# Node products bank by bank over the round, later marks, and a running sum spread over the rounds in a graph kernel's count stage

## What was changed

The node products of a unit are issued bank by bank within each group of four rows instead of row by row, and are spread over half windows 1 to 23 instead of 5 to 23. PE signals when a bank is complete; DVE adds the three banks at windows 1, 2 and 3 of the next round instead of all three at window 3. The marks of the side group, and all that follows them, move to later windows. The running sum's ten steps go between POOL's scatters, one in every third round from round 26.

```diff
+                bank_made = sem("bank_made", ctx)
...
-                SHIFT = 5
+                SHIFT = 1
...
-                PICK_AT = 2
-                MOVE_AT = 4
-                NUMBER_AT = 5
-                MIX_AT = 8
-                SUM_AT = 13
-                MIX_KEPT_AT = 3
-                VAL_KEPT_AT = 6
+                PICK_AT = 6
+                MOVE_AT = 8
+                NUMBER_AT = 9
+                MIX_AT = 14
+                SUM_AT = 18
+                MIX_KEPT_AT = 6
+                VAL_KEPT_AT = 8
+                ADD_AT = (1, 2, 3)
...
+                    def scan_step(n):
+                        old, new, d = scan[n % 2], scan[1 - n % 2], 1 << n
+                        if n == 0:
+                            link(pool.tensor_copy(count_f[:, :], sched[:, 1, :]))
+                            link(pool.tensor_copy(old[:, :], sched[:, 1, :]))
+                        link(pool.tensor_tensor(new[:, d:], old[:, d:], old[:, 0:NG - d], ALU.add))
+                        link(pool.tensor_copy(new[:, 0:d], old[:, 0:d]))
+                        if n == SCANS - 1:
+                            link(pool.tensor_tensor(count_f[:, :], new[:, :], count_f[:, :], ALU.subtract))
+                            link(pool.tensor_copy(sched[:, 2, :], count_f[:, :]))
+                            link(pool.tensor_copy(extra_total[:, :], new[:, NG - 1:NG]))
+
+                    SCAN_FROM = 2 * LAG
...
                     for r in range(SG):
+                        if r >= SCAN_FROM and (r - SCAN_FROM) % 3 == 0 and (r - SCAN_FROM) // 3 < SCANS:
+                            scan_step((r - SCAN_FROM) // 3)
...
-                    link(pool.tensor_copy(count_f[:, :], sched[:, 1, :]))
-                    link(pool.tensor_copy(scan[0][:, :], sched[:, 1, :]))
-                    for n in range(SCANS):
...
                         if c == 2:
                             last.then_inc(unit_made, 1)
+                        elif i == ROUND - 1:
+                            last.then_inc(bank_made, 1)
...
-                                        unit(u, seg, k // 3, k % 3, sb_index, tail)
+                                        rows, bank = k // (3 * READ) * READ, k // READ % 3
+                                        unit(u, seg, rows + k % READ, bank, sb_index, tail)
...
-                    def add_out(u, seg, later, tail):
-                        for c in range(3):
-                            if c == 0:
-                                dve.wait_ge(unit_made, u * ROUND + ROUND)
-                                dve.sem_inc(turn, 1)
...
+                    def add_out(u, seg, c, later, tail):
+                        if c < 2:
+                            dve.wait_ge(bank_made, u * 2 + (c + 1))
+                        else:
+                            dve.wait_ge(unit_made, u * ROUND + ROUND)
+                        dve.sem_inc(turn, 1)
...
-                            if i == 3 and u is not None:
-                                add_out(u, seg, sb_index > 0, tail)
+                            if i in ADD_AT and u is not None:
+                                add_out(u, seg, ADD_AT.index(i), sb_index > 0, tail)
```

More of the change, by code:

```diff
@@ L840, in due @@
                         return i * GW_STEP // ROUND + (LAG + (k - 1) * FOLD if k else 0) + 1
-                    assert due(NS - 1, ROUND - 1) < SG
+                    def scan_step(n):
[10 more added lines that the diff above has]
+                    SCAN_FROM = 2 * LAG
+                    assert due(NS - 1, ROUND - 1) < SG and SCAN_FROM + 3 * SCANS < SG
                     for r in range(SG):
+                        if r >= SCAN_FROM and (r - SCAN_FROM) % 3 == 0 and (r - SCAN_FROM) // 3 < SCANS:
+                            scan_step((r - SCAN_FROM) // 3)
                         for k in range(NS):
@@ L1078, in copy_keys @@
                         dve.tensor_copy(code_now[:, to], key_w[:, at]).then_inc(keys_copied, 1)
-                    def add_out(u, seg, later, tail):
-                        for c in range(3):
-                            if c == 0:
-                                dve.wait_ge(unit_made, u * ROUND + ROUND)
-                                dve.sem_inc(turn, 1)
[L1085 to L1092, removed]
+                    def add_out(u, seg, c, later, tail):
[4 more added lines that the diff above has]
+                        dve.sem_inc(turn, 1)
+                        at = out_acc[:, bass.ds(seg * BLKS + 3 * c, 3), :]
+                        if later:
+                            dve.wait_ge(out_added, u * 3 + (c + 1 - 3 * FOLD))
+                        made = (a_ps if tail == 2 else out_ps)[:, c, 0:3 * OUT_F].rearrange("p (b f) -> p b f", b=3)
+                        if later:
+                            dve.tensor_tensor(at, at, made, ALU.add).then_inc(out_added, 1)
+                        else:
+                            dve.tensor_copy(at, made).then_inc(out_added, 1)
                     def pick_same(e):
```

## The program it belongs to

```python
h = jnp.maximum(_layernorm(x, axis=-1), 0.0)
deg = jnp.bincount(src, length=n)
norm = deg_inv_sqrt[src] * deg_inv_sqrt[dst]
agg = jax.ops.segment_sum(norm[:, None] * h[dst], src, num_segments=n)
x = x + relu(agg @ W.T + b)
...
# second layer: an MLP with three matrices over every edge,
# its messages averaged per dst node and added to x
```

## The kernel as it stood

| what | value |
|---|---|
| runs, us | 7336.42, 7316.84, 7318.23 (median 7318.23) |
| profiled execution, us | 7319.84, span 7318.0 |
| mean granted TensorE clock over the span | 0.835 of 2.4 GHz |
| count stage | from about 508 to 2232 us |

### Profiler output for the unedited kernel

One profiled execution on the slowest core, in us unless ns is written; L12 is line 12 of the kernel. 1 busy time (PEld: TensorE's weight loads), 2 busy tenths in 40 slices (PEclk: granted clock), 3 DMA queues, 4 the chain that ended last, 5 costly groups with the idle time before them and its releaser, 6 DMA issues. The chain is left out here.

```text
span 7318.0 us, 150711 instructions
## 1 busy us (share of the span) xinstructions
PE 5680.7 (78%) x40344; PEld 4576.8 (63%) x40345; DVE 3558.0 (49%) x11440; ACT 1676.4 (23%) x3086; POOL 4097.6 (56%) x3911
## 2 busy tenths in 40 slices
PE   4868999999985677777777777777777777777777
PEld 4856888888884455555555555555555555555556
DVE  8989888888845233333333333333333333333333
ACT  3236555555523111111111111111111111111110
POOL 1026555555566566666666666666666666666665
PEclk9989999999997777777777777777777777777778
DMA  9127888888885322222222222222222222222223
GB/s 154 12 52 224 263 262 262 262 262 262 262 226 110 91 68 67 68 69 68 67 69 67 68 68 68 68 67 68 68 68 67 68 66 68 68 68 67 69 68 61
DMA packets 654467, 816.51 MB, mean 112 GB/s; under 512 B 426784, under 2 KB 471554, under 8 KB 653856
## 3 DMA queue, kind: packets, MB, share of 16 engines
q1 hardware_dynamic: 478737, 592.97, 27.8%
q0 software_dynamic: 175616, 222.16, 14.0%
HBM read 564.19 MB, written 250.47 MB: 111 GB/s over the span
## 5 line engine op out<-in xcount | busy, mean ns | idle before, releaser
L1628 POOL DMA_INDIRECT p_got<-p_tab,idx_d x3136 | 2975.0, 949 | 1893.3 <-issue 877.4
L1594 PE MATMUL z<-w_sb,h 128*128 128x128 f32 x6272 | 1132.1, 338 | 876.5 <-ACT h L1614 667.0
L1594 PEld LDWEIGHTS z<-w_sb,h 128*128 128x128 f32 x6272 | 1071.1, 248 | 1049.6 <-ACT h L1614 803.9
L1614 ACT ACTIVATE h<-z,b_col 128x512 f32<-128x512 f32 x784 | 510.8, 685 | 4357.3 <-remote 2826.7
L1618 DVE TENSOR_TENSOR h<-z,nb 128x512 f32<-128x512 f32 x784 | 539.2, 688 | 1800.1 <-remote 1496.3
L835 POOL DMA_INDIRECT sum_tab<-val_s,idx_s x496 | 797.4, 1608 | 733.1 <-ACT val_s L943 610.6
L1583 PE MATMUL z<-ef,w1c_sb 128*128 128x512 f32 x1568 | 1145.5, 821 | 22.1 <-DMA ef<-in_edge_t 21.0
L981 PE MATMUL a_ps<-tile_r,pair_l 128*128 128x288 fp8e5 x5280 | 1010.5, 287 | 100.5 <-DVE tile_r L1067 51.9
L1610 PEld LDWEIGHTS seg_ps<-hot_d,h 128*128 128x128 f32 x6272 | 985.7, 239 | 127.0 <-issue 126.9
L1610 PE MATMUL seg_ps<-hot_d,h 128*128 128x32 f32 x6272 | 975.5, 306 | 113.1 <-DVE h L1618 111.2
L1002 PE MATMUL out_ps<-gw,a_got 121*128 121x144 bf16 x11340 | 1027.6, 226 | 39.5 <-issue 21.2
(11 more groups left out here) (201 smaller groups left out, 3726.2 us busy)
## 6 DMA issues: line engine op xcount, KB each, us to landing
a_tab<-stage SPq DMA_DIRECT2D x330, 576.0 KB
a_got<-a_tab SPq DMA_DIRECT2D x330, 576.0 KB
rel<-rel_row SPq DMA_DIRECT2D x392, 192.0 KB
p_got<-p_tab,idx_d POOLq DMA_INDIRECT x3136
ef<-in_edge_t SPq DMA_DIRECT2D x392, 64.0 KB
q_win<-q_tab SPq DMA_DIRECT2D x784, 24.0 KB
src_bc<-src_row SPq DMA_DIRECT2D x124, 128.0 KB
a_tab<-big SPq DMA_DIRECT2D x22, 472.5 KB
```

What stands on the lines that cost most here:

```text
L1594: last = pe.matmul(z2[:, j, :], h1_tile, w2_sb[:, :], start=True, stop=True)
L1628: pool.indirect_dma_start(p_rows[:, j, :], None, p_tab, bass.IndirectOffsetOnAxis(idx[:, j:j + 1], 0)).then_inc(landed, 16)
```

## On the chip

Faster: a run takes 1.5% less time than it did.

The changed kernel takes 7213.14 us (median of 7 runs, 7207.02 to 7221.71) beside 7326.54 us for the kernel before on the same chip (8 runs): a ratio of 0.9846, 95% interval 0.9832 to 0.986. Its profiled execution takes 7208.22 us, with a span of 7206.3 us. That is 112 us less than the profiled execution before, where the prediction summed 164: inside the stated range, but some 50 us short, and outside the range of its main case (PE-paced rounds, 7137 to 7185 us).

A forecast was written before the change was run, and what follows sets the result against it. PE was taken to bound the full rounds, at 13.23 of 14.56 us. Terms 122 + 3 + 19 + 23.9 - 4 = 164 us, from 7319.84, gave 7156, or 7154 us for the median; range 7132 to 7230.

The forecast's parts named there:

- main case: Full rounds paced by PE, chance 0.70, with its own range of 7137 to 7185 us.
- What bounds the kernel: Full rounds: PE is the bound, needing 13.23 us of the 14.56 a round; 1.33 us is lost at the seam.
- Node products over the whole round: Full rounds: products from half window 1 cover ACT's eviction; 13.3 us a round, 122 us gained, bounds 0 to 129.
- the price of the steps: Ten rounds with running-sum steps: POOL's additions block DVE at the memory ports; 4 us charged, 10 at the upper end.
- has 5.6 us to spare: Full rounds: POOL gets its values five half windows later, but its 5.6 us of waiting a round covers that.
- the rival of rounds near 13.9 us: Full rounds: DMA, DVE or a late add holds rounds near 13.9 us; total near 7210 us, chance 0.16.
- The count of half windows for the banks: Start of full rounds: each bank is free two half windows early or more, so nothing is charged.
- Marks later: Marks, their products and sums move to later windows; cost 0 in full rounds.
- The start: DVE's 8.04 us wait for the first source row can hold tiles of four more windows; 3 us gained, 0 to 3.4.
- The running sum: Stage end: its 23.9 us move into ten rounds, hidden in POOL's waiting; gain 23.9 us, bounds 14 to 23.9.
- the tail: Last 13 rounds, node products only: 8.0 us each instead of 9.46; 19 us gained, bounds 0 to 27.

The follow-up runs named there:

- the later sums: Changed kernel with the sums' products at half window 19 instead of 18 and ACT's copy of the sums behind window 9 instead of 8; ratio 0.9844.
- the last experiment: Changed kernel with gathers over all eleven rounds, running-sum steps behind them, and two plain POOL instructions between the two gathers left in a row; ratio 0.9795.
- the run that waits for them: Changed kernel in which POOL, in rounds with two gathers, waits for each gather's rows to land before issuing anything else; ratio 0.988.
- the later sums and spread gathers: Changed kernel with gathers over all eleven rounds, sums' products at half window 19 and the copy of the sums behind window 9; ratio 0.9795.

## Afterwards

### Why the prediction was right, and where it missed

**What bounds the kernel: right.** PE's own pace was put at 13.23 us a round; quiet rounds take 13.32, and 13.33 is the mean once POOL's gathers stand apart. (With the later sums quiet rounds take 13.2, so the floor was put a trifle high.)

**Node products over the whole round: the mechanism right, the term mis-sized.** The sum has 122 us for this term; 96 rounds gave 78.6, the price of the steps included, and 85.4 with the running sum at the end. What is missing are the 43 us between the quiet 13.32 and the mean 13.77, and they lie in the 36 rounds with two gathers: these are 41 us too long, the other 60 together 2. The step that failed is that POOL was cleared by length alone ("has 5.6 us to spare" a round): its time did suffice, but a transfer right behind a gather delays PE's updates by 1 us and more, and a PE with no slack left cannot take that. The kernel before had the same two gathers in the same rounds, with 1.3 us of slack in each, and paid 0.15 us for them (14.68 against 14.53). The delay was there to be seen (timelines of PE, POOL and ACT in the kernel before):

```profile
1506.66 0.54 PE L1015 MATMUL mix_ps<-pick,hot_s 128*96 128x128 bf16 x4
1506.69 1.17 POOL L823 DMA_INDIRECT gw<-g_tab,gw_row  x1 [0.31 <-DVE idx_s L1118]
...
1508.31 0.58 ACT L937 CAST mix<-mix_ps 96x512 bf16<-96x512 f32 x1 [1.47 <-PE mix_ps L1015]
```

ACT's copy of the marks begins 1.1 us after their products end. In the 36 rounds with two gathers this distance has a median of 0.73 us, in the other 61 it is 0.12. In the head three of the four rounds with two gathers already took 12.2 to 13.0 us beside 10.3.

So the case given 0.70 did not come, and the rival of rounds near 13.9 us, given 0.16, is what the mean did (13.77). That the time lies in the stated range is owed to this rival's share of it, and in part to luck, as the cause is one that it did not name: it named DMA and DVE, and the last experiment has rounds of 13.33 us at 287 GB/s, more than the 278 of the changed kernel.

**The count of half windows for the banks: right.** PE waits for no add. The old order, with everything else kept, costs 2.2 us a round.

**Marks later, "cost 0 in full rounds": right, and short of the truth on both sides.** Left where they were, they would have cost 0.6 us a round beside the new adds. In the head, which the step did not look at, a half window is 10.33 / 24 = 0.43 us, so four of them are 1.72 us, hardly more than the 1.51 us that lie between marks' products and sums. PE and ACT stood still there (timelines of PE and of ACT in the changed kernel):

```profile
598.81 0.41 PE L987 MATMUL a_ps<-tile_r,pair_l 128*128 128x288 fp8e5 x2 [0.62 <-issue]
```

```profile
599.97 0.32 ACT L949 COPY val_s<-mix_ps 128x192 f32<-128x192 f32 x1 [0.77 <-issue]
```

The quiet head rounds became 10.9 to 11.0 us; with five half windows they are 10.5, and 5.8 us come back.

**The start: the wait right, the gain nothing.** DVE's wait for the first source row went from 8.04 us to 5.25, 2.8 us where 3 were taken. The longer head rounds spent it again: PE starts the builds of round 13 at 656.83 us instead of 656.88.

**The running sum right, the tail mis-sized.** The two together gave 36.2 us where 19 + 23.9 = 42.9 were summed. The running sum left the end with its 23.8 us. The tail gave about 12, not 19: by the node products (2072.80 to 2194.44 before, 1992.46 to 2101.25 after) a tail round took 9.36 us and takes 8.37, where the prediction had 9.46 and 8.0. The price of the steps was put at 4 us and was 6.8, but for another reason in the main: 5.4 us of it (19.53 - 14.16) is the one round in which the last step pushed gathers and scatters together. The memory port did block DVE as the earlier trace rows had shown, and even for a copy with a single input. The Trainium skill has that in "SBUF — State Buffer", section "Who interferes with whom": copies, too, can take the shared port pair, and the later of the two instructions blocks. The trace agrees (1.48 us instead of 0.16); what it cost is nothing, as DVE has over 1 us a round to spare.

### What to carry to other kernels

Taking the slack out of the bounding engine brings to light every small delay that the slack used to hide, so before summing a gain over many rounds, look in the trace of before for events that come in some rounds only, and ask what each would cost an engine that cannot wait. Here the late copies by ACT in 32 of 36 rounds, harmless then, were the sign. An engine off the critical path is cleared by its idle time only if its instructions leave the others alone. Here POOL's gathers wanted no other indirect transfer behind them for about 2 us.

### What the runs showed of the hardware

An indirect transfer that POOL issues 0.30 us behind an indirect gather delays the semaphore updates of PE's products to about the transfer's end. Behind a pair of gathers evictions begin 0.8 to 1.8 us late in the changed kernel, and a round takes 14.4 instead of 13.3 us (medians). With all gathers ahead of the scatters they are 1.3 us late in rounds with one gather and 2.7 in rounds with two, which take 2.4 us and more longer. It does so whether the second transfer is a gather or a scatter, and at each of the places in the round that were tried. A plain addition 0.04 us behind a gather does not do it, nor does a gather 2.0 us behind another with 1.7 us of plain instructions in between, although rows took 4 us on average to land in the run that waits for them.

Scatters behind scatters come three times a round and do it seldom: in the changed kernel one of 438 evictions of windows that ended beside them was more than 0.5 us late, with the later sums and spread gathers 25 of 402. Gathers behind scatters made evictions up to 0.5 us late in the last experiment, which cost no round anything. What decides between these cases, and what inside the chip holds the updates back, stays open.
